# The unread identity products between the first batch's steps, left out of a transformer tower kernel

## What was changed

All nine calls of `keep_clock` go, and the helper with them. Nothing else is touched: no wait, no semaphore count, no other engine's stream.

```diff
--- before.py
+++ after.py
@@ -508,17 +508,9 @@
             pe.sem_inc(fold_ps, 1)
             pe.wait_ge(ident_made, 2)
 
-            def keep_clock(products):
-
-
-                for _ in range(products):
-                    nc.tensor.matmul(ps_bc[:, 0:PARTS], ident[:, :], ident[:, :], start=True, stop=True)
-
-            keep_clock(6)
 
             pe.wait_ge(edge_in, 16 * 2)
             nc.tensor.transpose(ps_up[0][0:H, 0:2 * TAPS], edge_rows[:, :], ident[0:2 * TAPS, 0:2 * TAPS]).then_inc(edge_rows_ps, 1)
-            keep_clock(5)
 
             def weigh_edges():
                 pe.wait_ge(turned_in, 16)
@@ -736,7 +727,6 @@
                 if front is not None:
                     if first:
                         pe.wait_ge(conv_out_made, 3)
-                        keep_clock(8)
                         pe.wait_ge(w1_in, 16)
                     up(front, 0)
                     turn_gates(front, ffn)
@@ -754,21 +744,16 @@
                 elif q == 3:
                     pe.wait_ge(win_t_dve, 1)
                 turn_tile(q, win_first, turn_banks)
-                if q < TILES - 2:
-                    keep_clock(1)
-                elif q == TILES - 2:
+                if q == TILES - 2:
                     weigh_edges()
-            keep_clock(2)
             pe.wait_ge(conv_in, 16)
             pe.wait_ge(conv_w_made, 1)
             convolve(0)
             weigh_scores()
             turn_convolution(0)
             turn_windows(1, range(0, 3), first_turn_banks)
-            keep_clock(4)
             turn_z1(z1_first_made, 1)
             turn_windows(1, range(3, TILES), first_turn_banks)
-            keep_clock(3)
             pe.wait_ge(wa_made, 2)
             pe.wait_ge(gate_wh_in, 16)
             iteration(0, None, 1, 2, first=True)
```

## The computation

```python
idx = jnp.clip(x[..., None] + offsets, 0, INP_SIZE - 1)          # 9 table rows a token
h = jnp.einsum('btkh,ohk->bto', emb[idx], W) + b
# attention on the normalised h
e = f1[:, :, None] + f2[:, None, :]
e = jnp.where(e > 0, e, ALPHA * e)
h = h + elu(jnp.matmul(softmax(e), _layernorm(h) @ W_att))
# experts on z = _layernorm(h)
gate_logits = z @ gate_w + gate_b
topk_vals, topk_idx = jax.lax.top_k(gate_logits, 2)
hid = relu(jnp.einsum('bsh,ehf->bsef', z, w1) + b1)
expert_out = jnp.einsum('bsef,efh->bseh', hid, w2) + b2
y = z + sum(softmax(topk_vals) * chosen(expert_out))
out = h + _layernorm(y) * gamma + beta
```

## The kernel as it stood

| | before |
|---|---|
| median of 3 runs | 173.89 us (173.58 to 176.4) |
| the profiled execution | 173.89 us, its span 172.0 us |
| TensorE busy (PE) | 148.2 us, 86% of the span, 845 instructions |
| VectorE, ScalarE, GpSimd busy | 113.7, 83.0, 86.2 us |
| chain that ended last | PE 58%, POOL 13%, issue 11%, DVE 10% |
| the products of the identity (L515) | 72 instructions, 11.4 us busy |

### Profiler output for the unedited kernel

The page is one execution under the profiler, slowest core; times in us unless marked ns, Lnnn a source line. Parts: engine busy times, 40 slices in busy tenths (PEclk is TensorE's granted clock), DMA queues, the critical chain, the costliest instruction groups (busy, mean ns, idle before and its releaser), DMA issues.

```text
span 172.0 us, 2685 instructions
## 1 busy us (share of the span) xinstructions
PE 148.2 (86%) x845; PEld 81.5 (47%) x845; DVE 113.7 (66%) x378; ACT 83.0 (48%) x158; POOL 86.2 (50%) x96
## 2 busy tenths in 40 slices
PE   6678797878889999998999999699989868999830
PEld 6565675865554745543566234164623414223230
DVE  3834659495949979862996799779774774333334
ACT  2212424132168087566563786437177644778400
POOL 4771367247600237805472596539249352964520
PEclk9999999999999999999999999999999999999975
DMA  5677604503320000000000000000000000000000
GB/s 117 152 230 187 250 0 137 137 0 91 120 69 0 4 2 2 0 0 4 0 0 30 0 4 2 0 0 0 30 2 4 0 0 0 0 30 0 4 2 30
DMA packets 2818, 7.06 MB, mean 41 GB/s; under 512 B 676, under 2 KB 1444, under 8 KB 2788
## 3 DMA queue, kind: packets, MB, share of 16 engines
q0 software_dynamic: 1280, 4.72, 9.9%
q1 hardware_dynamic: 1328, 1.96, 3.7%
q10 hardware_dynamic: 196, 0.21, 0.4%
HBM read 6.36 MB, written 0.52 MB: 40 GB/s over the span
## 4 chain that ended last, share of the span: by engine, by line
PE 58%; POOL 13%; issue 11%; DVE 10%; DMA 3%; ACT 3%; POOLq 1%; ACTq 0%; DVEq 0%
PE bank L645 16%; PE bank L662 15%; PE bank L609 7%; PE bank L651 5%; POOL win L275 4%; POOL moe L292 3%; PE bank L570 3%; DVE scaled L983 3%; DMA win_first<-in_emb,window_at 2%; POOL ln_rstd L281 2%; ACT hidden L421 2%; PE bank L690 2%; PE bank L538 2%; PE bank L628 2%; POOL win_first L263 2%
## 5 line engine op out<-in xcount | busy, mean ns | idle before, releaser
L421 ACT ACTIVATE hidden<-bank,ffn_raw 128x512 f32<-128x512 f32 x64 | 40.5, 684 | 21.4 <-PE bank L645 21.4
L645 PE MATMUL bank<-z_t,w_sb 64*128 64x512 f32 x128 | 39.5, 629 | 0.7 <-ACT hidden L421 0.7
L292 POOL TENSOR_TENSOR moe<-moe,scaled 128x512 f32<-128x512 f32 x23 | 30.0, 1306 | 19.7 <-DVE scaled L983 19.1
L983 DVE SCALAR_TENSOR_TENSOR scaled<-bank,ffn_raw,gate_bc 128x512 f32<-128x512 f32 x32 | 23.9, 748 | 21.9 <-PE bank L662 20.1
L662 PE MATMUL bank<-hidden,ffn_raw 128*64 128x512 f32 x128 | 34.5, 618 | 1.0 <-DVE scaled L983 0.9
L281 POOL TENSOR_TENSOR ln_rstd<-ln_var,minus_half 128x4 f32<-128x4 f32 x12 | 13.3, 1110 | 36.4 <-DVE ln_var L867 36.2
L427 ACT ACTIVATE gate_bc<-bank 128x512 f32<-128x512 f32 x32 | 19.0, 594 | 6.8 <-PE bank L651 6.6
L609 PEld LDWEIGHTS bank<-hv,probs 128*128 128x128 f32 x128 | 14.7, 192 | 4.0 <-issue 3.8
L651 PE MATMUL bank<-gates_t,spread 64*128 64x512 f32 x32 | 16.0, 501 | 0.6 <-ACT gate_bc L427 0.6
L662 PEld LDWEIGHTS bank<-hidden,ffn_raw 128*64 128x64 f32 x128 | 6.3, 134 | 21.5 <-DVE scaled L983 11.9
L609 PE MATMUL bank<-hv,probs 128*128 128x65 f32 x128 | 15.4, 277 | 0.9 <-DVE probs L920 0.9
(11 more groups left out here) (126 smaller groups left out, 214.6 us busy)
## 6 DMA issues: line engine op xcount, KB each, us to landing
ffn_raw<-in_ffn_cols SPq DMA_DIRECT2D x1, 524.0 KB, 8.8
w_sb<-in_w SPq DMA_DIRECT2D x1, 512.0 KB, 7.2
out<-y_out SPq DMA_DIRECT2D x4, 128.0 KB, 1.7
turned_raw<-in_turned_small ACTq DMA_DIRECT2D x1, 176.5 KB, 3.4
conv_w<-in_conv_chunks SPq DMA_DIRECT2D x1, 160.0 KB, 2.8
id_bc<-in_id_row SPq DMA_DIRECT2D x1, 128.0 KB, 2.7
win<-in_emb,window_now POOLq DMA_INDIRECT x8, 3.6
rows_raw<-in_rows_bc SPq DMA_DIRECT2D x1, 72.0 KB, 5.8
```

Source lines behind the costliest of these rows:

```text
L292: pool.tensor_tensor(moe[:, :], moe[:, :], now, ALU.add).then_inc(moe_added, 1)
L421: act.activation(hidden[:, e % (2 * HIDDEN_PAIRS), :], ps_up[e % UP_SLOTS][:, :], ACT.Relu, bias=b1_cols[:, e:e + 1]).then_inc(hidden_made, 1)
L645: nc.tensor.matmul(ps_up[a][:, :], w1_sb[half, pair, :], z2_t[b % 2][half, :], start=True, stop=True).then_inc(up_ps, 1)
L983: nc.vector.scalar_tensor_tensor(scaled[:, pair % SUM_SLOTS, :], ps_down[:, :], b2_cols[:, pair:pair + 1], gate_bc[:, pair % BC_SLOTS, :], ...
```

## Forecast, written ahead of the run

The prediction took a serial chain in the first 50 us, then expert pairs filling TensorE, as the bound. From 173.9 us, minus 0.9 gained, plus 2.5 slow start and 2.5 for one fall, it reached 178.0 us, range 173.2 to 184.0.

## Measured

Slower: a run takes 3.7% more time than it did.

| | before | after |
|---|---|---|
| median of 12 runs each | 173.94 us (173.58 to 179.34) | 183.23 us (180.09 to 183.75) |
| ratio, with its 95% interval | | 1.0369 [1.0311, 1.0427] |
| the profiled execution, its span | 173.89, 172.0 us | 181.13, 179.3 us |
| TensorE busy | 148.2 us, 845 instructions | 148.9 us, 773 instructions |
| mean granted clock in the span | 0.982 | 0.952 |

The kernel is slower by 3.7%, or 6.4 us. The ratio compares the faster executions of each kernel (five of twelve after and nine of twelve before), while the other seven of the changed kernel took 183.19 to 183.75 us, which is why it is smaller than the quotient of the two medians. Seventy-two instructions are gone, and the engine is busy 0.7 us longer.

What follows compares the result with a forecast made beforehand.

Steps and rivals of the forecast that it cites:

- The slow start, forecast at 2.5 us: Near 7 to 10.5 us: two tiles of transposes and the edge products run at half speed, about 2.5 us more.
- the worse case: First convolution: it would cost 2.38 us again if it too were slow.
- One later fall among three waits, forecast at 2.5 us: Waits near 20, 35 and 45 us lose their filling; one clock fall among them, priced like one convolution, 2.5 us.
- The gain of 0.9 us: Products leave the path: some 0.3 us back at 44.28 us, about 0.6 us at 22.89 us, nothing from the others.
- the 0.6 us: At 22.89 us: six instructions taking 0.83 us go; the projection's input is ready early, so about 0.6 us come back.
- The other side, 173.3 us: Slow transposes fill the early waits, the clock rises near 10.5 us and never falls in the waits: 173.3 us, not slower.

Runs made afterwards that it cites:

- the first four experiments: Four kernels, each leaving one stretch out of the kernel before: first fifteen, middle seven, six at 35 us, eight at 44 us; traced 184.62, 174.72, 175.18, 176.38 us.

## Review

### Why the prediction was right in its direction and short in its sum

**The main cause.** The products kept TensorE's clock at its full level in the traced execution of the kernel before. Without them the traced execution has a slow start and four half-speed stretches, near 26, 43, 53 and 118 us, and its last fold starts 7.32 us later than before. 3.16 us of this are the slow start; 2.50 us come from the three falls up to 55 us, and 1.6 us from the fourth. With only the fifteen products ahead of the first convolution put back, the first part vanished (0.01 us left at 17 us) and 3.85 us remained. The slow start and the falls are shown; how much of the timed 6.4 us belongs to each is known for these single traces only.

**The slow start, forecast at 2.5 us** for transposes and edge products at half speed until about 10.5 us. Right in kind, and too small. The first tiles' transposes and the edge products ran at half speed, as forecast, and put the convolution back by 1.83 us. The prediction had the clock at full level by then, and named the convolution's doubling, 2.38 us, as the worse case; the truth lay between, sixteen instructions in 3.27 us in place of 1.95. The term measured 3.16 us (3.58 us with those fifteen products alone left out).

**One later fall among three waits, forecast at 2.5 us.** This is the step that failed: there were four. All three waits that the prediction named, near 20, 35 and 45 us, had their fall. They cost unlike amounts. The one near 26 us brought 0.8 us. That near 43 us made the convolution last 3.52 us in place of 1.95, but most of that was given back 2 us later, where TensorE had waited before; with the six products near 35 us alone left out, the lag went from 1.11 us back to -0.19. The one near 53 us brought 1.4 us, after 0.25 us in a wait for the gates ahead of it. With the 0.1 us left of the second they are 2.50 us, which is by luck the price set for one. The fourth, near 118 us, was not foreseen at all and cost 1.6 us; it is what takes the lag from 5.7 to 7.3 us.

**The gain of 0.9 us,** 0.3 us of it from the eight products near 44 us and 0.6 us from the three near 23 us. The time for which the products held TensorE was read rightly and the net was not. The first up products followed the group ahead of them 1.8 us sooner: they lag 2.27 us where that group lags 4.03. Behind them a wait of 2.51 us for the gates opened, the clock fell, and the second up products took 1.72 us in place of 1.13. Likewise the 0.6 us: the projection came 0.16 us nearer to the group ahead of it, for the transposes ahead of it were already slow. What the products held was less than what they kept.

**The other side, 173.3 us.** It needed the slow transposes to fill the waits, so that the clock rises near 10.5 us and never falls. They did fill them, TensorE being busy for 7.13 of the 8 us from 7 to 15 us, and yet the clock rose only within the convolution that began at 15.99 us.

**The sum.** Forecast 173.9 - 0.9 + 2.5 + 2.5 = 178.0 us; by the ratio it is 173.9 x 1.0369 = 180.3 us. The range of 173.2 to 184.0 us held it. The direction and the kind of cost were right; the number of falls and what each cost were not.

**What stays open.** The fall near 118 us stands in a stretch from which nothing was removed. The kernel before has the same wait of 1.40 us there, at the same full clock ahead of it, and no fall. TensorE's timeline in it, then in the changed kernel:

```profile
111.57 1.10 PE L690 MATMUL bank<-fold,moe 128*128 128x64 f32 x8 [1.40 <-POOL moe L292]
112.61 1.13 PE L645 MATMUL bank<-z_t,w_sb 64*128 64x512 f32 x4
```

```profile
117.24 1.56 PE L682 MATMUL bank<-fold,moe 128*128 128x64 f32 x8 [1.40 <-POOL moe L292]
118.73 2.08 PE L637 MATMUL bank<-z_t,w_sb 64*128 64x512 f32 x4
```

It came in the traces with the six products near 35 us alone left out, with the first fifteen alone out, and in both with products put back; it did not come with the middle seven or the eight near 44 us alone left out. Lags at that point of -0.15, 2.33 and 5.67 us have it and 0.91 and 2.29 us do not, so the size of the delay doesn't tell. Whether the change makes these falls likelier, or only moves them, was not tried. The products don't always keep the clock either: beside the first four experiments one execution of the kernel before took 173.72 us at a mean granted clock of 0.99 and another 179.74 us at 0.943.

The times also weigh the start more than the lags do. All sixteen executions without the eleven products at the start took 179.73 us or more, and the four with nothing but these eleven in place took 175.04 to 183.26 us. With the fifteen ahead of the first convolution alone left out, the trace lags 3.58 us by 44 us, while the fastest execution was 6.0 us above the fastest of before (179.73 against 173.72). Its mean granted clock was 0.98, about that of the kernel before in its trace (0.982), so recorded falls hardly explain the other 2.4 us. The slow start may have lasted longer there, which the granted clock doesn't show; that execution has no trace, and the question stays open. The mean clock alone doesn't tell the time in any case: with only the eleven in place one execution took 175.04 us at 0.943, where the kernel before took 179.74 us at 0.943.

### What to carry to other kernels

Unread matmuls in a wait are worth their place where real, serial work of TensorE follows: here 36 of them, 11.4 us of busy time mostly inside waits, saved 6.4 us (3.7%). Ask of each stretch what stands behind it. By single traces, eleven products ahead of the first data were worth 3.2 us, four between the first tiles and the convolution nothing that a trace showed, and six in a wait whose loss is caught up by a later wait nearly nothing. Such prices need several executions: with the seven middle products left out one took 174.72 us and three took 177.76 to 179.74 us. A product on the path costs its duration only if nothing behind it waits longer.

### What the runs showed of the hardware

- The granted clock was at one of two levels in the traces, 1.00 or 0.50, and it often falls late: at 116 to 117 us of the changed kernel TensorE did nothing and the clock was full; the half-speed stretch lay on 118 to 121 us, on real work. The Trainium skill, "TensorE: Matmul & The Clock Gate", section "HAM oscillation — how this bites in real kernels", tells of a loop that waits for its data: the gate closes over the wait, and the next burst starts slow. The traces agree in part: the slow stretches follow waits, and waits of 1.4 to 2.5 us came before them, though the same wait of 1.40 us had no fall behind it in the kernel before. But in the changed kernel the clock was full through each wait and fell 0.4 to 1.0 us into the next burst. With the first fifteen products alone left out it did fall inside a wait, at 46.8 us, 0.45 us ahead of the next matmul:

```profile
46.00:47.00 1.00, 0.00 (x0) 0.00 (x0) 0.60 (x1) 0.00 (x0) 0.52 (x2) 0.88 0.84 226
47.00:48.00 1.00, 0.77 (x4) 0.80 (x5) 0.86 (x9) 0.04 (x1) 0.69 (x1) 0.50 0.15 60
```

- The clock can fall in unbroken work. In the kernel with the eight products near 44 us left out, the attention's 32 small matmul instructions ran back to back from 28.90 us, after 0.94 us of idle time, and the clock fell inside them at 31.6 us. The kernel before ran them from 28.86 us, after 0.93 us of idle time, at the full clock. The stretch of the fall:

```profile
30.00:31.00 1.00, 1.00 (x11) 1.00 (x11) 0.74 (x2) 0.00 (x0) 0.22 (x2) 1.00 0.63 124
31.00:32.00 1.00, 1.00 (x9) 1.00 (x9) 0.00 (x0) 0.00 (x0) 0.88 (x1) 0.81 0.42 171
32.00:33.00 1.00, 1.00 (x6) 1.00 (x7) 0.00 (x0) 0.00 (x0) 0.00 (x0) 0.50 0.51 74
```

- The moment of the rise moves from run to run. The first matmuls up to 7 us are the same in six of the kernels. The ten instructions at 4.55 us took 1.71 us in the kernel before, 1.83 us with the fifteen put back, 2.27 us with the six alone left out and 2.50 us with the eight alone left out. The same page, section "What's actually happening", says that one kernel shows different numbers of slow matmuls in different runs; by that rule one trace is one draw. The traces agree, from 1.71 to 2.50 us for the same ten.
